# A gated attention and FFN kernel on one core: the first two chunks in halves, the weight loads in another order, no filling products

### What is the reference?

```python
xn = layernorm(x)                                    # (4, 512, 512)
q, k, v = split(xn @ Wqkv + bqkv)                    # one head of 128
s = softmax(q @ k.T / sqrt(128)) @ v @ Wo + bo
hidden = silu(xn @ gate_w.T) * (xn @ up_w.T)         # weights -1, 0, 1 times a scale of each row
g = silu(hidden @ down_w.T)
out = x + s * g
```

### What does the change do?

Chunks 0 and 1 of the first group are both done in halves of the tokens, with the high products of the first half ahead of the transposes of tiles 2 and 3. GpSimd issues two pairs of weight loads at the start instead of three, and each later pair one chunk later in its order. SyncE holds the loads of wqkv and wo until the first pair has landed, and those of the second group's x until the second pair has. VectorE finishes the shifts of tiles 0 and 1 before the statistics of tile 3. ScalarE's first tanh waits for one scale instead of two. The products of `ones` are left out, and three PSUM banks move.

```diff
-        xt_bank = lambda h, g: psum[:, ((0, 1), (6, 7))[h][g], :].rearrange("p (j s) -> p j s", j=2)
+        xt_bank = lambda h, g: psum[:, ((0, 1), (4, 5))[h][g], :].rearrange("p (j s) -> p j s", j=2)
...
-        NORM_BANK = psum[:, 0, 0:2]
-        GU_NORM_BANK = psum[:, 4, 0:1]
-        WARM_BANK = psum[:, 3, 0:P]
+        NORM_BANK = psum[:, 1, 0:2]
+        GU_NORM_BANK = psum[:, 0, 0:1]
...
             load_x(0)
-            sp.wait_ge(x_loaded[0][TT - 1], 16)
+
+            sp.wait_ge(gu_loaded[0], 32)
             for n in range(2):
                 sp.dma_start(wqkv_sb[:, bass.ts(n, HC // 2)], wqkv_rows[:, bass.ts(n, HC // 2)]).then_inc(
                     wqkv_loaded[n], 16)
             sp.dma_start(wo_sb[:], wo).then_inc(wo_loaded, 16)
+            sp.wait_ge(gu_loaded[1], 32)
             load_x(1)
...
             pool.wait_ge(x_loaded[0][1], 16)
-            for k in range(3):
+            for k in range(2):
                 load_gate_up(k)
             for b in range(B):
                 for c in range(FC):
                     take_hidden_lo(b, c)
                     if b == 0 and c == 3:
                         take_qkv_lo(0, range(0, 2))
-                    if b == 0 and c < 4:
-                        load_gate_up(c + 3)
+                    if b == 0 and c + 2 < WP:
+                        load_gate_up(c + 2)
...
-            act.wait_ge(scales_made, 2)
+            act.wait_ge(scales_made, 1)
             gate_tanh(0, 0)
...
-            for k in range(2):
+            for k in range(6):
                 first_newton(0, k)
                 first_newton(1, k)
-            first_stats(2)
-            for k in range(2, 4):
-                first_newton(0, k)
-                first_newton(1, k)
-            first_variance(2)
-            first_newton(0, 4)
-            first_newton(1, 4)
-            first_stats(3)
-            first_newton(0, 5)
-            first_newton(1, 5)
-            first_negate(2)
-            first_variance(3)
+                if k == 2:
+                    first_stats(2)
             first_shift(0)
             first_shift(1)
+            first_stats(3)
+            first_variance(2)
+            first_variance(3)
+            first_negate(2)
+            first_negate(3)
             first_guess(2)
-            first_negate(3)
+            first_guess(3)
             first_newton(2, 0)
-            first_guess(3)
...
-            def first_chunk_hi(h):
+            def first_chunk_hi(c, h):
                 cols = bass.ts(h, HS)
                 pe.wait_ge(gu_loaded[0], 32)
-                for bank, w in ((gate_bank(0), gate_w), (up_bank(0), up_w)):
+                for bank, w in ((gate_bank(c), gate_w), (up_bank(c), up_w)):
                     for j in range(HC):
                         pe.wait_ge(xhi_made, 2 * h + j // 2 + 1)
-                        nc.tensor.matmul(bank[:, cols], w[:, j, 0:P], xn_hi[:, 0, j, cols], start=(j == 0), stop=False)
+                        nc.tensor.matmul(bank[:, cols], w[:, j, bass.ts(c, P)], xn_hi[:, 0, j, cols],
+                                         start=(j == 0), stop=False)
...
             pe.wait_ge(ones_made, 1)
-            warm_up(WARM_UP[0])
             pe.wait_ge(identity_made, 2)
             transpose_first_xn(0)
-            warm_up(WARM_UP[1])
             transpose_first_xn(1)
-            warm_up(WARM_UP[2])
+            first_chunk_hi(0, 0)
+            first_chunk_hi(1, 0)
             transpose_first_xn(2)
             transpose_first_xn(3)
-            first_chunk_hi(0)
-            first_chunk_lo(0)
-            first_chunk_hi(1)
-            first_chunk_lo(1)
+            first_chunk_lo(0, 0)
+            first_chunk_lo(1, 0)
+            first_chunk_hi(0, 1)
+            first_chunk_lo(0, 1)
             pe.wait_ge(gu_square_made, 1)
             nc.tensor.matmul(GU_NORM_BANK, ones[:], square_parts[:, 2:3], start=True, stop=True).then_inc(gu_norm_full, 1)
-            gate_chunk(0, 1)
+            first_chunk_hi(1, 1)
+            first_chunk_lo(1, 1)
```

More of the change, by code:

```diff
@@ L34, in gated_attention_ffn @@
     HT = TT // 2
-    WARM_UP = (24, 1, 1)
     LN_STEPS = 13
@@ L1081, in first_chunk_lo @@
-            def first_chunk_lo(h):
+                        nc.tensor.matmul(bank[:, cols], w[:, j, bass.ts(c, P)], xn_hi[:, 0, j, cols],
+                                         start=(j == 0), stop=False)
+            def first_chunk_lo(c, h):
                 cols = bass.ts(h, HS)
-                for bank, w, full in ((gate_bank(0), gate_w, gate_full), (up_bank(0), up_w, up_full)):
+                for bank, w, full in ((gate_bank(c), gate_w, gate_full), (up_bank(c), up_w, up_full)):
                     for j in range(HC):
@@ L1085, in first_chunk_lo @@
                         pe.wait_ge(xlo_made, 2 * h + j // 2 + 1)
-                        last = nc.tensor.matmul(bank[:, cols], w[:, j, 0:P], xn_lo[:, 0, j, cols], start=False,
-                                                stop=(j == HC - 1))
+                        last = nc.tensor.matmul(bank[:, cols], w[:, j, bass.ts(c, P)], xn_lo[:, 0, j, cols],
+                                                start=False, stop=(j == HC - 1))
                     if h == 1:
                         last.then_inc(full, 1)
-            def warm_up(count):
-                for _ in range(count):
-                    nc.tensor.matmul(WARM_BANK, ones[:], ones[:], start=True, stop=True)
```

### What did one profiled run look like?

How to read it: one execution, slowest core, us unless ns; L and a number is a source line. 1 busy time by engine, 2 the same in 40 slices (tenths; PEclk the granted TensorE clock), 3 DMA queues, 4 the chain that set the end, 5 groups by cost and what they waited for, 6 DMA issues and landing times.

```text
span 371.1 us, 5420 instructions
## 1 busy us (share of the span) xinstructions
PE 363.8 (98%) x2092; PEld 189.5 (51%) x2092; DVE 217.1 (58%) x455; ACT 138.1 (37%) x241; POOL 119.6 (32%) x113
## 2 busy tenths in 40 slices
PE   7989999999999999999999999999999999999996
PEld 7744464464474444644456444464447444444445
DVE  6678877766666654377657655334256665443336
ACT  2663665325116443333212744233211654334101
POOL 5066348837101234432600234433200123433100
PEclk9999999999999999999999999999999999999999
DMA  7999546950014444000014643000001450000011
GB/s 170 297 305 193 74 99 106 157 53 1 28 72 143 99 99 129 0 3 0 19 40 132 98 99 71 2 1 2 0 28 72 137 91 14 2 0 1 2 57 57
DMA packets 54585, 27.36 MB, mean 74 GB/s; under 512 B 39328, under 2 KB 48544, under 8 KB 54560
## 3 DMA queue, kind: packets, MB, share of 16 engines
q1 hardware_dynamic: 39504, 21.51, 22.3%
q0 software_dynamic: 14624, 5.51, 12.8%
q10 hardware_dynamic: 432, 0.02, 0.1%
HBM read 20.99 MB, written 4.19 MB: 68 GB/s over the span
## 4 chain that ended last, share of the span: by engine, by line
PE 93%; DMA 5%; POOL 1%; DVE 0%; issue 0%; SPq 0%; DVEq 0%
PE psum L946 56%; PE psum L1068 26%; DMA up_w<-in_up_t 4%; PE psum L963 4%; PE psum L968 2%; PE psum L1034 1%; PE psum L1033 1%; PE psum L1022 1%; PE psum L1017 1%; PE psum L1016 1%; PE psum L1036 1%; DMA x_both<-in_x 1%; POOL gate_w L319 0%; POOL up_w L319 0%; SPq L252 0%
## 5 line engine op out<-in xcount | busy, mean ns | idle before, releaser
L346 POOL TENSOR_TENSOR hid_lo<-hidden,hid_hi 128x512 f16<-128x512 f32 x56 | 65.5, 1169 | 208.1 <-ACT hid_hi L452 208.0
L1068 PE MATMUL psum<-down_w,hid_hi 128*128 128x512 f16 (+2 forms) x336 | 88.8, 308 | 0.0
L1068 PE MATMUL psum<-down_w,hid_lo 128*128 128x512 f16 (+2 forms) x336 | 88.4, 308 | 0.0
L946 PE MATMUL psum<-xn_hi,gate_w 128*128 128x512 f16 x220 | 83.4, 379 | 1.4 <-DMA up_w<-in_up_t 1.4
L946 PE MATMUL psum<-xn_hi,up_w 128*128 128x512 f16 x220 | 83.4, 379 | 0.0
L946 PE MATMUL psum<-xn_lo,up_w 128*128 128x512 f16 x220 | 83.4, 379 | 0.0
L946 PE MATMUL psum<-xn_lo,gate_w 128*128 128x512 f16 x220 | 83.4, 379 | 0.0
L452 ACT ACTIVATE hid_hi<-hidden 128x512 f16<-128x512 f32 x56 | 35.2, 629 | 94.5 <-DVE hidden L729 94.5
L723 DVE SCALAR_TENSOR_TENSOR gate_act<-gate_act,psum 128x512 f32<-128x512 f32 x56 | 38.4, 685 | 51.8 <-ACT gate_act L447 51.7
L729 DVE SCALAR_TENSOR_TENSOR hidden<-gate_act,hid_scale,psum 128x512 f32<-128x512 f32 x56 | 41.9, 748 | 10.6 <-PE psum L946 9.3
L447 ACT ACTIVATE gate_act<-psum,tanh_scale 128x512 f32<-128x512 f32 x56 | 38.1, 681 | 25.4 <-PE psum L946 22.7
(11 more groups left out here) (128 smaller groups left out, 396.2 us busy)
## 6 DMA issues: line engine op xcount, KB each, us to landing
x_both<-in_x SPq DMA_DIRECT2D x16, 256.0 KB, 6.0
x_out<-in_x SPq DMA_DIRECT2D x16, 256.0 KB, 3.4
out<-x_out SPq DMA_DIRECT2D x12, 256.0 KB, 2.0
gate_w<-in_gate_t POOLq DMA_DIRECT2D x7, 256.0 KB, 9.8
up_w<-in_up_t POOLq DMA_DIRECT2D x7, 256.0 KB, 11.1
down_w<-in_down_t POOLq DMA_DIRECT2D x4, 448.0 KB, 9.3
wqkv_sb<-in_wqkv SPq DMA_DIRECT2D x2, 384.0 KB, 6.3
out<-x_out SPq DMA_DIRECT2D x4, 128.0 KB, 1.7
```

What stands on the lines that cost most here:

```text
L346: nc.gpsimd.tensor_tensor(hid_lo[:, c, :], hidden[:, c % 2, :], hid_hi[:, c, :], ALU.subtract).then_inc(lo_made, 1)
L946: last = nc.tensor.matmul(out, stationary, moving, start=(n == 0), stop=(n == len(terms) - 1))
L1068: last = nc.tensor.matmul(down_bank(n, lo, hi), half[:, c, bass.ts(t, P)], down_w[:, c, lo:hi], start=(c == 0 and half is hid_hi), stop=(c ...
```

### How long did it take before?

| | before |
|---|---|
| time, median of 3 runs | 372.77 us |
| time of the profiled execution | 372.91 us |
| its span in the trace | 371.1 us |
| PE busy | 363.8 us (98%) |
| DVE, ACT, POOL busy | 58%, 37%, 32% |
| chain that ended last | PE 93%, DMA 5%, POOL 1% |

### What was expected?

TensorE sets the end, gapless from chunk 2, so its start decides: 8.45 + 10.0 + 0.6 + 1.7 = 20.75 us against 21.19, a gain of 0.45 us. Predicted 372.3 us, range 371.0 to 374.0.

### Faster or slower?

The kernel now needs 0.88% more time.

| | before | after |
|---|---|---|
| time, median (10 runs each) | 372.52 us | 376.27 us |
| ratio, 95% interval | | 1.0088 (1.0073 to 1.0104) |
| time of the profiled execution | 372.91 us | 376.57 us |
| its span in the trace | 371.1 us | 374.8 us |
| PE busy | 363.8 us (98%) | 360.2 us (96%) |

What follows compares the result with a forecast made beforehand.

Steps and rivals of the forecast that it cites:

- the wait of 1.40 us for the second pair of weights would go: Start of chunk 2: with other loads sent behind, the second pair lands several microseconds ahead of 21.19 us, removing the wait.
- the little slack that the forecast gave to wqkv: Later loads: wqkv, issued before the norm products, and pair three seem to have a little slack, but not much.
- the transposes would start near 8.45 us: TensorE's first transpose: at 8.45 us instead of 9.16, as tile 3's 0.69 us of statistics move behind the first shifts.
- the missing products would cost 1.7 us: TensorE's start: without the fill, transposes and first halves pay the slow pace until about 12.5 us, (4.05 - 0.6) / 2.
- the 10.0 of work at full pace: TensorE from first transpose to end of norm products: 10.63 us before, about 10.0 without a 0.19 us wait and filling products.
- The forecast's end at 12.5 us: TensorE's start: the slow pace was taken to last until about 12.5 us, with an evacuation gap of some 0.6 us.
- the 6 a microsecond: Fill before the change: 6 products a microsecond at first and 11 from 4 us on, about 3 us after it began.
- the sum: Start of chunk 2: 8.45 + 10.0 + 0.6 + 1.7 = 20.75 us against 21.19, a gain of 0.45 us.
- The forecast's own counter-case: TensorE slow until about 15 us, third pair a microsecond late for chunk 4: about 374.6 us; slower by over 0.5%: 0.11.
- the change is worth what it moves the start of chunk 2: Whole kernel: TensorE runs without a gap from chunk 2 to the last down products, so the 0.45 us there is the gain.
- high products of chunk 1 ahead of the transposes only fill TensorE's time: Start of chunk 2: not stated as a term; the forecast treats that start as a sum of TensorE's own work.
- the expected gain of the loads: Start of chunk 2: earlier second pair removes the 1.40 us wait, along with 0.19 us for the first pair.

### Why was the prediction wrong?

The main cause: without the 26 products of `ones` TensorE runs at half pace (near 1.2 GHz instead of 2.4, worked out below) for some 8 us of its first work, and half of chunk 1 was put ahead of the end of chunk 0. So the hidden tile of chunk 0 (the product of its gate and up values, which VectorE makes) comes 4.0 us late (22.05 instead of 18.05 us). From that tile to the scores (the products of q and k) a chain on VectorE, ScalarE and GpSimd takes 18.3 us; it ends with qkv_lo, the low half of q and k. Nothing behind the scores makes up for it. Putting the products back alone gives 373.54 us, ending chunk 0 first alone 374.09, both 372.62, against 376.27 with the change and 372.35 to 372.52 before.

| kernel | hidden tile of chunk 0 | chunk 2 | scores | span less scores |
|---|---|---|---|---|
| before | 18.05 | 21.19 | 36.74 | 334.4 |
| the change | 22.05 | 23.11 | 40.36 | 334.4 |
| products of ones put back | 19.05 | 20.11 | 37.37 | 334.3 |
| chunk 0 ended first | 19.60 | 21.94 | 38.13 | 334.4 |
| both | 18.87 | 20.57 | 37.18 | 334.5 |
| before, without the products | 19.93 | 21.53 | 38.26 | 334.3 |

All are starts in us in the profiled executions, which took up to 0.9 us more than the median of their kernel. The last column is constant: these kernels differ in time only by when the scores start. Scores less hidden tile is 18.3 us in four of the five kernels below the first (18.5 with chunk 0 ended first, where ScalarE waits another 0.2 us for the end of chunk 1), whatever chunk 2 does. In the kernel before it is 18.7, as the chain there also waits for TensorE: ScalarE stood 0.37 us at 32.70 for the products of q and k. That is about its slack: in those four kernels the scores come late by the delay of the hidden tile less 0.36 to 0.38 us.

- **That the wait of 1.40 us for the second pair of weights would go: right.** With the other loads sent behind, no product waits for weights in the trace, and pair three, issued later, was not late for chunk 4 either. Of the little slack that the forecast gave to wqkv, the changed kernel had enough; with the products put back and chunk 0 ended first ScalarE waited 1.58 us for it in the execution that was traced.
- **That the transposes would start near 8.45 us, since VectorE's 0.69 us of statistics move behind the first shifts: right.** They start at 8.49.
- **That the missing products would cost 1.7 us, with the pace slow until about 12.5 us: the mechanism right, the size wrong.** The pace rose near 17 us in the traced execution. Between the transposes' start and chunk 2 lie 14.62 us; less the 10.0 of work at full pace, 0.78 of waiting for the evacuation and 0.23 for the squares, 3.6 us are the price of the pace. The forecast's end at 12.5 us follows from no row: it had one trace, in which the products of ones ran at half pace for about 3 us (the 6 a microsecond that it reads there are records, two to a product, which the sum does not use). Four kernels without the products (one of them differing from the changed kernel only in where VectorE does its later statistics) kept the slow pace until about 14 to 17 us, for 5.6 to 8.5 us. What sets this length stays open: even the unbroken products of ones kept the half pace for 3 to 6 us. The forecast's own counter-case, a slow pace until about 15 us and 374.6 us, had this half right; its other half, a late third pair, did not come.
- **That the change is worth what it moves the start of chunk 2, as TensorE has no gap behind it: this step failed.** Chunk 2 moved by 1.92 us, the time by 3.7. TensorE's lack of a gap hid that the side chain was almost as long: before, the last qkv_lo ended at 36.61 us (35.45 plus 1.16) and the scores began at 36.74, and a delay of more than about 0.37 us at the hidden tile moves them. With the products put back, chunk 2 starts 1.08 us earlier than before, the hidden tile 1.00 us later, and the kernel is 0.35% slower.
- **That high products of chunk 1 ahead of the transposes only fill TensorE's time: an omission.** The sum counted TensorE's work regardless of order. The scale of the hidden values hangs on a product behind chunk 0; the change moved this product from 15.38 to 20.16 us. With chunk 0 ended first it came at 17.72 instead of 20.16 without the products of ones, and at 16.35 instead of 17.17 with them. The hidden tile follows it by 1.89 us in the changed kernel and by 2.67 in the one before, where ScalarE's first tanh waits for the scale; so the tile comes 4.0 us late and not 4.8.

Why the expected gain of the loads did not show: it lies ahead of chunk 2, on TensorE's side, and with the products put back and chunk 0 ended first the scores still wait 0.91 us for the side chain in the traced execution. That kernel, with loads and VectorE's order still changed, is level with the kernel before, 1.0005 (0.9994 to 1.0016).

The pace is seen in the distances, not in the clock column. Stretches of the changed kernel (us; length, busy us and count of PE, PEld, DVE, ACT and POOL; clock; DMA share; GB/s):

```profile
12.00:14.00 2.00, 2.00 (x12) 1.44 (x10) 0.57 (x1) 0.00 (x0) 0.00 (x0) 1.00 1.17 332
...
18.00:20.00 2.00, 2.00 (x21) 1.80 (x19) 0.44 (x1) 0.63 (x3) 0.00 (x0) 1.00 0.79 166
```

Both show a granted clock of 1.00, and yet 256 columns take 0.21 us in the first and 0.11 in the second: 256 / 0.213 us is 1.2 GHz, the lower level, and 256 / 0.109 us is near 2.4 GHz, the upper one. The Trainium skill, "TensorE: Matmul & The Clock Gate", Part 1 (the HAM clock gate), says that the throttled clock is the default and that activity releases it; the trace agrees, with half pace in every first stretch of work, the products of ones included. The same part of the Trainium skill warns that the recorded clock events are not fully to be trusted; the column above, 1.00 at half pace, agrees.

### What carries over to other kernels?

When an engine runs without a gap, measure how much slack the side chains have before valuing a change by that engine alone: here the chain to the scores had about 0.37 us, so an earlier chunk 2 gained nothing and a later first chunk cost its delay less that. Products that compute nothing can be worth their place when TensorE would otherwise idle: leaving them out cost 1.6 us in the kernel before and 2.7 us in the changed one, but 1.5 us (374.09 against 372.62) once chunk 0 ended first there. In a fixed order of an engine, put first what the longest chain of other engines hangs on, not what happens to be ready.

### What did the runs show of the hardware that was not expected?

The half pace does not last equally long, even under the same work. Three kernels run the 24 products of `ones` (48 records) from the same moment without a gap: the kernel before, the changed kernel with the products put back, and that with chunk 0 ended first as well. TensorE's first row in each:

```profile
1.14 6.98 PE L1093 MATMUL psum<-ones 128*128 128x128 f32 x48 [1.14 <-POOL ones L311]
...
1.14 7.70 PE L1089 MATMUL psum<-ones 128*128 128x128 f32 x48 [1.14 <-POOL ones L312]
...
1.14 8.52 PE L1089 MATMUL psum<-ones 128*128 128x128 f32 x48 [1.14 <-POOL ones L312]
```

The records go from some 6 to 11 in a microsecond at about 4, 5.5 and 7 us, so the half pace lasted about 3, 4 and 6 us. Without the products it lasted 5.8 us in unbroken work (9.22 to about 15.0), 7.4 us with a gap of 0.78 us and chunk 0 ended first (8.32 to about 15.7), and 8.5 us in the changed kernel (8.49 to about 17). But the kernel that differs from the changed one only behind 30 us, with the same gap, had full pace from about 14 us, after 5.6 us, and its chunk 2 started 1.58 us earlier. So the gap does not explain the difference, and one trace does not give the length of the half pace; no run here shows what sets it.

This may be why the runs of the changed kernel spread from 374.97 to 376.66 us; it was not traced for each of them. An estimate fits: with the hidden tile of chunk 0 at 20.47 us, as in the kernel just named, 18.3 us to the scores and 334.4 us from there, the span would be 373.2 us, and that is the span of the two fastest runs, 374.97 and 375.03 us.
